# Expert layer: inputs weighted in the transposed layout, with routing weights spread over the partitions through device memory

## What was changed

The 16 routing weights of each token are turned to 16 rows by one pair of transposes, copied to SBUF (`cT`), stored to a flat array in device memory (`crow`, 16 KB), and read back by two transfers that write the same 8 rows of 256 to all 128 partitions (`cB`, 1 MB each). The transposed input `xT`, which the router already had, is then multiplied by them: the gate's half on VectorE, between the two sums of the down projection, the up's half on GpSimd. The scaled copies, their transposes and their copies out of PSUM are gone. `xT` has two buffers, and the router's logits come one quarter of the gate projection earlier.

```diff
-        xT = sb("b_xT", [P, L])
+        xT = [sb(f"b_xT{i}", [P, L]) for i in range(2)]
+        cT = sb("b_cT", [2 * NE, L])
+        cB = sb("b_cB", [P, 2 * NE, L])
+        crow = [nc.dram_tensor(f"b_crow{i}", (2 * NE, L), F32).ap() for i in range(2)]
-        xc = sb("b_xc", [P, T, 2 * NE, D])
...
+        @block.sync
+        def _(e):
+            for n in range(NSEQ):
+                e.wait_ge(ar.sem, ar.at("ctc", n))
+                if n:
+                    e.wait_ge(vr.sem, vr.at("xg", n - 1))
+                    e.wait_ge(gr.sem, gr.at("xu", n - 1))
+                e.dma_start(crow[n % 2], cT[:, :]).then_inc(flat, 16)
+                e.wait_ge(flat, 16 * (n + 1))
+                for r in range(2):
+                    row = crow[n % 2][r * NE:(r + 1) * NE, :].rearrange("(o x) l -> o (x l)", o=1)
+                    e.dma_start(cB[:, r * NE:(r + 1) * NE, :].rearrange("p x l -> p (x l)"), row.to_broadcast([P, NE * L]))\
+                        .then_inc(wide[r], 16)
+        @block.gpsimd
+        def _(e):
+            for n in range(NSEQ):
+                p = n % 2
+                if n >= 2:
+                    e.wait_ge(pm_.sem, pm_.at("u", n - 2))
+                e.wait_ge(ar.sem, ar.at("xT", n))
+                e.wait_ge(wide[1], 16 * (n + 1))
+                e.tensor_tensor(xcT[p][:, NE:2 * NE, :], cB[:, NE:2 * NE, :], xT[p][:, :].unsqueeze(1).to_broadcast([P, NE, L]), ALU.mult)\
+                    .then_inc(gr.sem, 1)
...  VectorE
-                    for x in range(2 * NE):
-                        for t in range(T):
-                            j = 2 * t + x // NE
-                            e.tensor_scalar(xc[:, t, x, :], X[:, n, t, :], cb[:, j, x % NE:x % NE + 1],
-                                            None, ALU.mult).then_inc(vr.sem, 1)
...
+                    summed(m, 0)
+                if R:
+                    n, p = R
+                    e.wait_ge(wide[0], 16 * (n + 1))
+                    e.tensor_tensor(xcT[p][:, 0:NE, :], cB[:, 0:NE, :], xT[p][:, :].unsqueeze(1).to_broadcast([P, NE, L]), ALU.mult)\
+                        .then_inc(vr.sem, 1)
+                if M:
+                    summed(m, 1)
...  ScalarE
-                    for x in range(2 * NE):
-                        e.wait_ge(pr_.sem, pr_.at("ct", n, 2 * NE - 1 - x))
-                        e.activation(xcT[p][:, x, :], pm[x % 2][:, 0:L], ACT.Copy).then_inc(ar.sem, 1)
+                    e.wait_ge(pr_.sem, pr_.at("ct", n))
...
+                    e.activation(cT[:, :], pm[0][0:2 * NE, 0:L], ACT.Copy).then_inc(ar.sem, 1)
...  TensorE
-                        for x in range(a, b):
-                            e.wait_ge(vr.sem, vr.at("xc", n, T * (2 * NE - 1 - x)))
...
-                                m = e.transpose(pm[x % 2][:, t * P:(t + 1) * P], xc[:, t, x, :], ident[:, :])
+                        e.wait_ge(vr.sem, vr.at("cb", n))
+                        for t in range(T):
+                            m = e.transpose(pm[0][0:2 * NE, t * P:(t + 1) * P], cb[:, 2 * t:2 * t + 2, :].rearrange("p j n -> p (j n)"),
+                                            ident[:, :])
...
-                                e.wait_ge(ar.sem, ar.at("ctc", m))
+                                e.wait_ge(vr.sem, vr.at("xg", m))
...
+                                e.wait_ge(gr.sem, gr.at("xu", m))
...
                 r_xt()
-                m_experts(0, 0, 2)
+                m_experts(0, 0, 1)
                 r_lg()
-                m_experts(0, 2, 4)
-                m_experts(1, 0, 1)
-                r_ct(0, 4)
-                m_experts(1, 1, 2)
-                r_ct(4, 8)
-                m_experts(1, 2, 3)
-                r_ct(8, 12)
-                m_experts(1, 3, 4)
-                r_ct(12, 16)
+                m_experts(0, 1, 4)
+                m_experts(1, 0, 2)
+                r_ct()
+                m_experts(1, 2, 4)
                 m_ld()
```

More of the change, by code:

```diff
@@ L495, in moe_phase @@
         rgu, rd, iota = experts.rgu, experts.rd, experts.iota
-        xT = sb("b_xT", [P, L])
+        xT = [sb(f"b_xT{i}", [P, L]) for i in range(2)]
+        cT = sb("b_cT", [2 * NE, L])
+        cB = sb("b_cB", [P, 2 * NE, L])
+        crow = [nc.dram_tensor(f"b_crow{i}", (2 * NE, L), F32).ap() for i in range(2)]
+        flat = ctx.enter_context(nc.semaphore("b_flat"))
         lg = sb("b_lg", [P, 3 * T, NE])
@@ L526, in moe_phase @@
         route = "mx*{0} ix*{0} xf df sm p0 p1 oh*{0} o2*{0} cb"
-        pr_ = Steps(ctx, nc, "b_pe_r", f"xt lg ct*{2 * NE}")
-        vr = Steps(ctx, nc, "b_dve_r", "lc " + route.format(2 * T) + f" xc*{T * 2 * NE}")
-        ar = Steps(ctx, nc, "b_act_r", f"xT ex ctc*{2 * NE}")
+        pr_ = Steps(ctx, nc, "b_pe_r", "xt lg ct")
+        vr = Steps(ctx, nc, "b_dve_r", "lc " + route.format(2 * T) + " xg")
+        ar = Steps(ctx, nc, "b_act_r", "xT ex ctc")
+        gr = Steps(ctx, nc, "b_pool_r", "xu")
+        wide = [ctx.enter_context(nc.semaphore(f"b_wide_{k}")) for k in "gu"]
         pm_ = Steps(ctx, nc, "b_pe_m", "g*2 u ld d0 d1")
@@ L572, in top2, with summed @@
                 e.wait_ge(st.sem, st.at("cb", n))
+            def summed(m, t):
+                e.wait_ge(pm_.sem, pm_.at(f"d{t}", m))
+                for x in range(NE):
+                    if x:
+                        e.wait_ge(vm.sem, vm.at(f"acc{t}", m, NE - x))
+                    e.scalar_tensor_tensor(acc[:, t, :], pdown[t][:, x * D:(x + 1) * D], cb[:, 2 * T + t, x:x + 1],
+                                           acc[:, t, :] if x else X[:, m, t, :],
+                                           ALU.mult, ALU.add).then_inc(vm.sem, 1)
             def run(R, M):
@@ L619, in run @@
                     e.wait_ge(pr_.sem, pr_.at("xt", n))
-                    e.activation(xT[:, :], pm[0][:, 0:L], ACT.Copy).then_inc(ar.sem, 1)
+                    if n >= 2:
+                        e.wait_ge(gr.sem, gr.at("xu", n - 2))
+                    e.activation(xT[p][:, :], pm[0][:, 0:L], ACT.Copy).then_inc(ar.sem, 1)
                     e.wait_ge(vr.sem, vr.at("df", n))
@@ L659, in r_lg, with r_ct @@
                         for t in range(T):
-                            m = e.matmul(pm[1][:, t * 2 * NE:(t + 1) * 2 * NE], xT[:, t * P:(t + 1) * P], rgu[:, :],
+                            m = e.matmul(pm[1][:, t * 2 * NE:(t + 1) * 2 * NE], xT[p][:, t * P:(t + 1) * P], rgu[:, :],
                                          start=True, stop=True)
                         m.then_inc(pr_.sem, 1)
-                def r_ct(a, b):
+                def r_ct():
                     if R:
                         n, p = R
-                        for x in range(a, b):
-                            e.wait_ge(vr.sem, vr.at("xc", n, T * (2 * NE - 1 - x)))
-                            if x >= 2:
-                                e.wait_ge(ar.sem, ar.at("ctc", n, 2 * NE + 1 - x))
-                            for t in range(T):
-                                m = e.transpose(pm[x % 2][:, t * P:(t + 1) * P], xc[:, t, x, :], ident[:, :])
-                            m.then_inc(pr_.sem, 1)
+                        e.wait_ge(vr.sem, vr.at("cb", n))
+                        for t in range(T):
+                            m = e.transpose(pm[0][0:2 * NE, t * P:(t + 1) * P], cb[:, 2 * t:2 * t + 2, :].rearrange("p j n -> p (j n)"),
+                                            ident[:, :])
+                        m.then_inc(pr_.sem, 1)
                 def m_experts(r, a, b):
@@ L681, in m_experts @@
                             if r == 0:
-                                e.wait_ge(ar.sem, ar.at("ctc", m))
+                                e.wait_ge(vr.sem, vr.at("xg", m))
                                 if later(m):
                                     e.wait_ge(vm.sem, vm.at("acc0", m - 1))
-                            elif later(m):
-                                e.wait_ge(vm.sem, vm.at("gu", m - 1))
+                            else:
+                                e.wait_ge(gr.sem, gr.at("xu", m))
+                                if later(m):
+                                    e.wait_ge(vm.sem, vm.at("gu", m - 1))
                         for j in range(a, b):
@@ L697, in m_ld @@
                         e.wait_ge(vm.sem, vm.at("gu", m))
-                        if R:
-                            e.wait_ge(ar.sem, ar.at("ctc", R[0]))
                         for t in range(T):
```

## The computation

```python
def _moe_linear(x, router_w, expert_w):
    logits = x @ router_w.T
    vals, idx = jax.lax.top_k(logits, 2)
    probs = jax.nn.softmax(vals, axis=-1)
    combine = einsum('tk,tke->te', probs, one_hot(idx, 8))
    out = zeros
    for e in range(8):
        out = out + combine[:, e:e + 1] * (x @ expert_w[e].T)
    return out
g = _moe_linear(xt, router_gate, w_gate)      # 128 -> 512
u = _moe_linear(xt, router_up, w_up)          # 128 -> 512
d = _moe_linear(silu(g) * u, router_down, w_down)
x = layernorm(x + d)
```

## Where the time went without the edit

| what | value |
|---|---|
| time, median of 3 | 4402.89 us (4401.92 to 4409.88) |
| the profiled execution: time, span | 4407.32 us, 4405.4 us |
| busy in the span: TensorE, VectorE, ScalarE, GpSimd | 95%, 76%, 56%, 48% |
| 300 to 500 us (expert stage): TensorE, VectorE, ScalarE, GpSimd busy | 193.3, 90.4, 36.7, 0.0 us |
| granted clock there | 0.97 |
| first transpose of pass 1 / first expert matmul of the last pass | 107.45 us / 893.24 us |
| last pass: end of the down projection | about 938.2 us |
| one row-wise product on VectorE, 128x1024 (`it`) | 1224 ns |
| one scaled copy on VectorE, 128x128 (`xc`) | 280 ns |
| one copy to `xcT` on ScalarE, 128x256 | 381 ns |

### One profiled run, no edit

How to read it: one execution, slowest core, us unless ns; L and a number is a source line. 1 busy time by engine, 2 the same in 40 slices (tenths; PEclk the granted TensorE clock), 3 DMA queues, 4 the chain that set the end, 5 groups by cost and what they waited for, 6 DMA issues and landing times.

```text
span 4405.4 us, 146512 instructions
## 1 busy us (share of the span) xinstructions
PE 4198.6 (95%) x64231; PEld 3055.4 (69%) x64231; DVE 3365.8 (76%) x7591; ACT 2452.5 (56%) x4522; POOL 2134.5 (48%) x1317
## 2 busy tenths in 40 slices
PE   5999999988699999999999999999999999999997
PEld 3777777666377777777777777777777777777776
DVE  6444444443688888888988888888888888989995
ACT  2111112112367667767776776676676776776664
POOL 1000000001466666666666666666666666666663
PEclk8999999999799999999999999999999999999999
DMA  3000000000011111111111111111111111111110
GB/s 130 1 1 1 1 1 1 1 1 1 19 40 40 36 49 46 44 40 35 50 49 40 41 40 49 50 39 37 39 50 50 40 36 40 54 46 44 38 41 26
DMA packets 70593, 152.46 MB, mean 35 GB/s; under 512 B 14523, under 2 KB 43078, under 8 KB 69574
## 3 DMA queue, kind: packets, MB, share of 16 engines
q1 hardware_dynamic: 69958, 143.09, 11.0%
HBM read 27.69 MB, written 2.10 MB: 7 GB/s over the span
## 4 chain that ended last, share of the span: by engine, by line
PE 64%; DVE 5%; ACT 3%; issue 1%; POOL 1%; DVEq 0%; POOLq 0%
PE pQ L1537 15%; PE pS L1521 8%; PE pM L1603 7%; PE pO L1581 7%; PE pM L1592 7%; PE pC L1637 5%; PE pO L1568 5%; PE pT L1568 4%; PE pT L1549 3%; PE pC L1647 3%; ACT sq L1406 2%; ACT pS L1390 1%; DVE rot L1256 1%; DVE m L1260 1%; DVE n L1271 1%
## 5 line engine op out<-in xcount | busy, mean ns | idle before, releaser
L1174 POOL TENSOR_TENSOR rot<-rot,m 128x1024 f32<-128x1024 f32 x384 | 905.4, 2358 | 397.2 <-DVE m L1260 397.2
L1166 POOL TENSOR_TENSOR rot<-rot,rn 128x1024 f32<-128x1024 f32 x384 | 732.9, 1909 | 280.7 <-DVE rn L102 280.7
L1406 ACT ACTIVATE sq<-pQ 128x1024 f32<-128x1024 f32 x384 | 393.7, 1025 | 461.3 <-PE pQ L1537 460.8
L1183 POOL TENSOR_TENSOR E<-E,rc 128x512 f32<-128x512 f32 x384 | 400.6, 1043 | 345.5 <-DVE rc L1246 345.2
L1256 DVE TENSOR_TENSOR rot<-pQ,tabl 128x1024 f32<-128x1024 f32 x384 | 461.7, 1202 | 36.0 <-ACT sq L1406 35.4
L1260 DVE TENSOR_TENSOR m<-pQ,tabl 128x1024 f32<-128x1024 f32 x384 | 466.1, 1214 | 0.0
L1568 PEld LDWEIGHTS pO<-PT,V 64*64 64x64 f32 x12288 | 388.7, 134 | 109.4 <-issue 100.7
L1271 DVE TENSOR_REDUCE n<-sq 128x16 f32<-128x1024 f32 x384 | 464.0, 1208 | 0.0
L1521 PEld LDWEIGHTS pS<-kT,qT 64*32 64x32 f32 x24576 | 361.9, 107 | 141.3 <-issue 105.2
L1521 PE MATMUL pS<-kT,qT 64*32 64x64 f32 x24576 | 426.5, 218 | 24.8 <-issue 14.2
L786 POOL MEMSET c_xn<- 128x48 f32 x1 | 0.1, 145 | 923.8 <-POOLq L493 923.8
(11 more groups left out here) (221 smaller groups left out, 7829.7 us busy)
## 6 DMA issues: line engine op xcount, KB each, us to landing
V<-V SPq DMA_DIRECT2D x192, 384.0 KB, 3.5
xs<-XT SPq DMA_DIRECT2D x192, 64.0 KB, 2.9
V<-V SPq DMA_DIRECT2D x96, 128.0 KB, 3.3
ys<-XT SPq DMA_DIRECT2D x192, 64.0 KB, 2.0
wq<-in_wqkv SPq DMA_DIRECT2D x6, 512.0 KB, 4.4
wk<-in_wqkv SPq DMA_DIRECT2D x6, 512.0 KB, 4.0
wv<-in_wqkv SPq DMA_DIRECT2D x6, 512.0 KB, 5.5
wo<-in_wo SPq DMA_DIRECT2D x6, 512.0 KB, 4.0
```

The costliest lines, as they stand in the source:

```text
L1166: e.tensor_tensor(r, r, rn[b % 2][:, c:c + HEADS].unsqueeze(2).to_broadcast([P, HEADS, HD]), ALU.mult)\
L1174: e.tensor_tensor(rot[j % RING][:, :], rot[j % RING][:, :], m2[:, :, :].rearrange("p h d -> p (h d)"), ALU.add)\
L1406: e.activation(sq[:, :], pQ[:, :], ACT.Square).then_inc(a_sq.sem, 1)
```

## Measured

The edit saved 1.8% of the run time.

| | before | after |
|---|---|---|
| time, median of 3 | 4402.89 us | 4326.75 us (4326.21 to 4329.58) |
| ratio, 95% interval | | 0.9818 [0.9805, 0.9831] |
| the profiled execution: time, span | 4407.32, 4405.4 us | 4326.21, 4324.4 us |
| start of TensorE's first transpose to first expert matmul | 17.96 us | 16.16 us |
| first expert matmul of pass 1 to that of the last pass (15 passes) | 785.31 us | 707.86 us |

The kernel is 76.1 us faster by the medians, whose quotient is 0.9827, inside the interval. The expert stage shows it: 5.16 us in each of 15 passes is 77.4 us, and the first pass, in which the chain has nothing to hide behind, became 1.8 us shorter. The spans of the two profiled executions are 81.0 us apart; 2.4 us of that lies behind the start of the last pass's down projection, in code that did not change.

A forecast was written before the change was run, and what follows sets the result against it. TensorE was taken to bound the expert stage. 4.6 us plus 1.7 us a pass, less 0.7 us, made 5.6 us; 15 times that less 2 us is 82 us, so 4321 us, range 4305 to 4350.

The forecast's parts named there:

- TensorE bounds the stage, and its program order sets the pass: Expert passes: TensorE never waits for long and its work follows program order; one pass takes 52.4 us.
- Transposes and waits removed less the new pair and the newly bare wait, 4.6 us a pass: TensorE, each of 15 passes: 6.6 us removed, about 0.6 us of transposes and a 1.39 us wait added.
- The wait for the gated product, hidden before behind the last transposes, is bare in every pass: TensorE waits 1.39 us for VectorE's gated product, as in the last pass, since nothing now covers it.
- The fall of TensorE's granted clock in the first down projection goes with the transposes, 1.7 us a pass: First down projection: 8.81 us after transposes, 7.11 us without; if the dip goes, 1.7 us more, 6.3 us a pass.
- 0.7 us a pass taken off for GpSimd's product beside VectorE's: GpSimd's product runs beside VectorE's and may slow it, so 0.7 us a pass is taken off the gain.
- The chain through device memory is hidden: Store about 2 us, transfers 5 to 8 us, landed about 33 us; product ends near 44 us, needed about 46 us.
- The first pass, whose chain is exposed, loses 2 us: In the first pass the new chain is exposed, so that pass loses some 2 us.

## Looking back

### Why the prediction was right, and the steps of it that missed

The main cause of the measured gain (76.1 us, ratio 0.9818) is TensorE's time: the 32 transposes that each of 15 passes had among its expert matmuls, with their waits for ScalarE's copies. Taking the transposes alone out of the old kernel, with all of VectorE's and ScalarE's copying kept, made it 83.8 us faster on its chip.

One group of eight transposes in the old kernel, a middle pass:

```profile
500.09 0.60 PE L672 MATMUL b_pm<-ident,b_xc 128*128 128x128 f32 x4
501.04 0.69 PE L672 MATMUL b_pm<-ident,b_xc 128*128 128x128 f32 x4 [0.35 <-ACT b_xcT L633]
501.56 3.62 PE L689 MATMUL b_pu<-b_xcT,b_wu 128*128 128x256 f32 x16
```

It takes 1.47 us to the next expert matmul; the fourth group, whose end the down router waited for as well, takes 2.20 us; all four 6.6 us. With 32 transposes that wait for nobody put into the new kernel, eight took 0.88 us, so 32 are 3.5 us of the 6.6 us. The other 3.1 us, nearly half, is what they waited.

Point by point:

- TensorE bounds the stage, and its program order sets the pass: right. TensorE was busy 193.3 of 200 us before. Every kernel in which TensorE's own work was changed moved by that work and by the clock, and the one that changed only the transfers did not move.
- Transposes and waits removed less the new pair and the newly bare wait, 4.6 us a pass: right, slightly small. The added transposes were counted as four at 0.6 us; there are two, and they cost 0.22 us from their start to the next matmul. The first down projection's time above 7.11 us sums to 23.9 us before and to 20.4 us after. Without that, a pass went from 50.76 to 45.83 us in the mean: 4.93 us.
- The wait for the gated product, hidden before behind the last transposes, is bare in every pass: right, 1.42 us against the 1.39 us of the old last pass.
- The fall of TensorE's granted clock in the first down projection goes with the transposes, 1.7 us a pass: this step failed. In the new kernel that projection took 8.81 us in 12 of 15 passes, and the clock was 0.50, the lower level of 1.2 GHz, for part of it; only 3.5 us came back in all 15 passes together, where 25.5 us had been put into the sum. The old kernel with its transposes alone left out shows the same: 8.81 us in 10 of 15 passes. The step had been inferred from the last pass, which has no transposes, but also no pair for the router and no other work of a next sequence. Two runs show what the fall hangs on in the new kernel, 1.4 us of waiting and 1.8 us of 8-column matmuls one after the other: with three wide matmuls in the wait the stage was 20.2 us shorter and no pass had a fall, and with the down router cut to a quarter it was 41.9 us shorter and no pass had one either. What made the clock fall in 11 of 15 passes of the old kernel, where the wait was 0.57 us, was not tested by itself. Why the last pass, which has the full wait and the full router in both kernels, shows no fall stays open.
- 0.7 us a pass taken off for GpSimd's product beside VectorE's: not needed. GpSimd's product did hold up VectorE, but at a small conversion of the down router's indices (2.54 us) whose delay had room; VectorE's own product took 2.28 us and ended 1.5 us before it was needed.
- The chain through device memory is hidden: right. 1.4 us for the store and 4.1 to 7.7 us for each transfer; with transfers for the first sequence alone, the stage took the same 738.8 us.
- The first pass, whose chain is exposed, loses 2 us: this step failed too, in sign. It became 1.8 us shorter. The old chain of scaled copies, transposes and copies back took 9.7 us, 1.2 us for every four transposes; in the new one TensorE waited 7.64 us between its transposes and the first expert matmul. The first line is the old kernel, the second the new one:

```profile
97.27 9.70 PE L672 MATMUL b_pm<-ident,b_xc 128*128 128x128 f32 x32 [5.13 <-DVE b_xc L584]
106.81 5.58 PE L727 MATMUL b_pg<-b_xcT,b_wg 128*128 128x256 f32 x16 [7.64 <-DVE b_xcT L633]
```

  About 1 us of that was lost again right behind it: these 16 matmuls took 5.58 us, at a granted clock of 0.50 from 106 to 110 us, where later passes take 3.62 us. That is 2.0 us too long, and the old kernel lost 0.9 us at the same place.

That the sum came so near is in part luck, as its errors met: it was 82 us, the two traces show 79 us for the stage and its first pass, and the kernel 76.1 us. The clock was counted too high by 22 us; the overlap that was taken off (10.5 us), the transposes less the pair and the wait (about 5 us) and the first pass (about 4 us) were counted too low.

What a reader should not take from the experiments' total times: the stages behind the experts are the same code in all of these kernels, and yet took from 3478.8 to 3491.8 us. Before the attention projections, TensorE's idle time with no releaser in the profile was 0.8 us in the old kernel, nothing in the changed one, and 7.3, 7.1 and 8.3 us in the three kernels whose later stages were the longest (transposes taken away, idle ones put in, wait filled). What makes that idle time was not tested.

### What to carry to other kernels

Where TensorE sets the pace, count transposes with the waits between them, from the start of the group to the start of the next matmul; here the waits were nearly half of the cost. A detour through device memory, 1 MB a transfer, cost nothing here, where the data was asked for 20 us before its use. When filler between two dependent steps is removed, look for the wait that it covered, and for short matmuls next to that wait: together they halved the clock for part of what followed, and a little independent wide work placed in the wait undid it.

### What the runs showed of the hardware

In the changed kernel TensorE's granted clock fell after 1.42 us of waiting and 1.8 us of 8-column matmuls; with the wait filled, or with a quarter of these matmuls, it fell in none of 16 passes. It fell from 1.00 to 0.50 for part of the first down projection, which then took 8.81 us, 1.70 us more than at 1.00. The Trainium skill's page "TensorE: Matmul & The Clock Gate", section "Part 1: The HAM clock gate", says that the array's clock has two levels, set by how busy TensorE has recently been; the 1.00 and 0.50 in this trace agree. It fell in 12 of 15 otherwise equal passes, and in 5 of 15 where idle transposes had been added. The three passes that were spared, the third, seventh and twelfth, were the same ones in the kernel with transfers for the first sequence alone. So something beside the work of a pass decides as well; what it is, the runs do not show.

GpSimd's product over 128x2048 took 4.50 us and VectorE's 2.28 us. VectorE's conversion of 16 integers took 2.54 us where GpSimd's product ran: it ended at 332.16 us and the product at 332.14 us. By groups of instructions, the mean of the 15 conversions of this shape after the change, and then that of the kernel with transfers for the first sequence alone, in which GpSimd's product runs at another time:

```profile
L585 DVE CAST b_ixf<-b_ix 128x16 f32<-128x16 uint32 x15 | 35.5, 2369 | 0.6
```

```profile
L582 DVE CAST b_ixf<-b_ix 128x16 f32<-128x16 uint32 x15 | 2.6, 175 | 0.6
```

The Trainium skill's page "SBUF — State Buffer", section "Who interferes with whom", says that copies and conversions on VectorE can use a port pair that GpSimd shares, and that whichever of the two comes second is blocked for the whole of the other's instruction. These two means, 2369 and 175 ns, agree with it. In the second kernel the product met another small instruction instead, the addition of a constant to 128x2 numbers, whose mean rose from 169 to 1219 ns.
